# Graph attention: a landed block of gathered rows is announced behind the next block's gathers, and the second half of the attributes is loaded earlier

## The chip, the core and the metric

The kernel runs on one core of one Trainium2 chip. The metric is the device time of one execution in microseconds, from the first to the last instruction and a little around it. An execution with the hardware profiler gives the trace that is read here; it is one execution, and its own time stands beside the median of the timed runs.

## The reference

Two graph layers over 12500 nodes with 256 features and 200000 edges that are sorted by their destination. The change lies in the first one, an attention layer with 8 heads of 32 features. Cut to what matters:

```python
h = (x @ W.T).reshape(n, H, D)
h_src, h_dst = h[src], h[dst]
alpha = einsum('ehd,hd->eh', h_src, a_src) + einsum('ehd,hd->eh', h_dst, a_dst)
enc = relu(edge_attr @ edge_W.T + edge_b).reshape(-1, H, D)
alpha = alpha + sum(enc * h_dst, axis=-1)
alpha = where(alpha >= 0, alpha, 0.2 * alpha)
ex = exp(alpha - segment_max(alpha, dst)[dst])
attn = ex / maximum(segment_sum(ex, dst)[dst], 1e-10)
out = segment_sum(h_src * attn[..., None], dst)
```

The second layer (two graph convolutions with batch norm and a dense layer) is computed in later stages that the change leaves alone.

## The kernel before

The program is a row of stages with a barrier between them: tables of the edges, node features (`h`), attention (`gat_phase`), and the convolutions. Only the attention stage is touched.

**Tiling.** Edges are taken in pairs of two chunks, 256 edges; there are 782 pairs (`PAIRS`). The nodes form 98 tiles of 128. A pair whose edges end in more than one tile is worked on once for each of them; such a piece of work is a unit, and 8 units (`UL`) make one slot. There are 110 slots (`UITERS`), each with 7 or 8 pairs that are new. Slots are pipelined over three steps: in slot s the scores of its own units are computed, those of slot s-1 go through softmax, and the units of slot s-2 are weighted and summed into their tiles. Each engine works through its own list in order, and semaphores tie the lists together.

**Source rows: GpSimd.** The rows `h[src]` come by indirect DMA from a table in HBM (`gat_table`), 128 rows a gather (L1037). Two pairs, that is 4 gathers, make a block (`fill`); there are 391 blocks and a ring of 10 places (`NB`). A block's place is free when the last unit of the block that held it has been weighted by VectorE (`wg_done`, L1296). The counts to wait for lie in a table, from which GpSimd loads registers for 8 blocks at a time (`load_frees`). Each place has its semaphore `rows_in`, which the gathers raise as they land. GpSimd waits for it and counts the block up in `rows_ready` (`announce`, L1023 and L1024), always in the order of the blocks. ScalarE waits for that count before it copies the source scores of a unit (`source`, L1092); TensorE adds the scores when all 8 units of a slot are there (`close`, L1398).

**Per slot loads: SP.** SP issues the loads of a slot in one row (`load`): tile numbers, destination rows of the nodes in four steps of two tiles (`nodes`, `ga_h`), the local ids, the lists for the sums, the edge attributes in two halves (`attrs`, `ga_att`), and seven lists for the scores (`score_lists`). Each waits until the buffer's last reader is done: the second half of the attributes for the eighth encoding matmul of the slot before (`enc_done`, L1370), the score lists for the row maxima of the slot two before (`diff_done`, VectorE L1282), the node steps for the products of the same tiles (`dst_done`). SP works in order, so a load behind a waiting one waits too.

**TensorE** takes a slot in 8 quanta (`quantum`): an encoding matmul (L1370, quanta 0 to 3 read the first half of the attributes, 4 to 7 the second) and six matmuls that spread the node rows over the edges (L1377). They run two quanta ahead of the dots (L1389); the weighted sums of slot s-2 (L1427) stand between them.

Of the kernel before, what the change touches and what calls it, by code (L numbers as in the profile page):

```python
# [46 lines left out]
PAIRS = -(-EDGES // PAIR)  # L47
# [8 lines left out]
PB = 2  # L56
PC = 2 * PB
NB = 10
BLOCKS = -(-PAIRS // PB)
USED = 2 * UL  # L60
# [29 lines left out]
def take_waits(eng, held):  # L90


    eng.sem_inc(held, 1)
# [672 lines left out]
def gat_phase(nc, sb, ps, sem, pair, held, A, const, acc, work, gat_table, h_parts, enc_parts, lists):  # L766
# [9 lines left out]
    ROUND = IG * IR  # L776
    LANES = P // 4
    FREES = 8
# [4 lines left out]
    with ExitStack() as ctx:  # L783
# [123 lines left out]
        with nc.Block() as block:  # L907
            @block.sync
            def _(sp):
# [25 lines left out]
                def tiles_of(x):  # L935
                    u = x.odd()
                    sp.dma_start(stab[u][:, :], AP(unit_table.tensor, x.at() * UL, [[0, 1], [1, UL]])).then_inc(stab_in[u], 16)

                def nodes(x, d, tiles):

                    a = x.at()
                    if not (isinstance(a, int) and a == 0):
                        sp.wait_ge(dst_done, QS * a + 2 * d + 2)
                        take_waits(sp, held)
                    for b in range(2 * d, 2 * d + 2):
                        sp.dma_start(hr[:, b, :, :].rearrange("p n k -> p (n k)"), h_parts[bass.ds(tiles[b] * P, P), :]).then_inc(h_in[d], 16)

                def score_lists(x):

                    m, u = x.at(), x.odd()  # L950
                    if not (isinstance(m, int) and m < 2):
                        sp.wait_ge(diff_done, m)
                        take_waits(sp, held)
                    for j in range(4):
                        sp.dma_start(flags[u][j * LANES:(j + 1) * LANES, :, :].rearrange("p n e -> p (n e)"),
                                     AP(flag_rows.tensor, m * (CH * 3 * P) + j * (3 * P), [[0, HEADS], [4 * 3 * P, CH // 4], [1, 3 * P]])).then_inc(list_in[u], 16)
                    sp.dma_start(pen[u][0:CH, :], AP(pen_rows.tensor, m * (CH * P), [[P, CH], [1, P]])).then_inc(list_in[u], 16)
                    sp.dma_start(lflags[u][:, :], AP(line_rows.tensor, m * LINE, [[0, HEADS], [1, LINE]])).then_inc(list_in[u], 16)
                    sp.dma_start(row_tab[u][0:1, :, :], AP(unit_table.tensor, m * UL + UNITS, [[0, 1], [UNITS, 2], [1, UL]])).then_inc(list_in[u], 16)
# [10 lines left out]
                def load(x, more):  # L970

                    u = x.odd()
                    a = x.at()
                    sp.wait_ge(stab_in[u], 16 * (x.half() + 1))
                    take_waits(sp, held)
                    tiles = registers(stab[u][0:1, :], mybir.EngineType.SP, 0, TILES - 1)
                    if more:
                        tiles_of(Slot(x.i, x.c + 1))
                    nodes(x, 0, tiles)
                    local_ids(x)  # L980
                    if not (isinstance(a, int) and a < 2):
                        sum_lists(Slot(x.i, x.c - 2))
                    attrs(x, 0)
                    nodes(x, 1, tiles)
                    nodes(x, 2, tiles)
                    score_lists(x)
                    nodes(x, 3, tiles)
                    attrs(x, 1)

                tiles_of(Slot(0, 0))  # L990
                sp.dma_start(ew[:, :], enc_parts).then_inc(s_ew, 16)
# [27 lines left out]
            @block.gpsimd  # L1019
            def _(pool):  # L1020
                def announce(v, r):

                    pool.wait_ge(rows_in[v], 16 * PC * (r + 1))  # L1023
                    pool.sem_inc(rows_ready, 1)  # L1024

                def fill(k, r, free, pairs, first=False):

                    v, n = k % NB, k // NB
                    if k % IG == 0:
                        pool.wait_ge(idx_in, 16 * (IR * r + k // IG + 1))  # L1030
                    pool.wait_ge(wg_done, free)
                    take_waits(pool, held)
                    for j in range(2 * pairs):
                        if j == 2 * pairs - 1 and not first:
                            announce((k - 1) % NB, r * (ROUND // NB) + (k - 1) // NB)
                        c = k % ROUND * PC + j
                        pool.indirect_dma_start(G[:, (v * PC + j) * HROW:(v * PC + j + 1) * HROW], None, gat_table,  # L1037
                                                bass.IndirectOffsetOnAxis(idx[:, c:c + 1], 0)).then_inc(rows_in[v], 16)

                nc.gpsimd.memset(grow_f[:, :], 1.0).then_inc(s_perm, 1)  # L1040
                pool.wait_ge(s_perm, 1)
                grown = grow_f[:, :].rearrange("s (j h d) -> s j h d", h=HEADS, d=4)
                nc.gpsimd.affine_select(out=grown, in_=grown, compare_op=ALU.is_equal, fill=0.0, base=0,
                                        pattern=[[-1, 4], [0, HEADS], [-4, 4]], channel_multiplier=1).then_inc(s_perm, 1)
                pool.wait_ge(s_padded, 1)
                nc.gpsimd.memset(of_head[0:HEADS, :], 1.0).then_inc(s_perm, 1)
                pool.wait_ge(s_perm, 3)
                headed = of_head[0:HEADS, :].rearrange("k (j h d) -> k j h d", h=HEADS, d=4)
                nc.gpsimd.affine_select(out=headed, in_=headed, compare_op=ALU.is_equal, fill=0.0, base=0,
                                        pattern=[[0, 4], [-1, HEADS], [0, 4]], channel_multiplier=1).then_inc(s_perm, 1)  # L1050
                pool.sem_inc(rows_ready, READY)
                pool.wait_ge(s_free, 1)
                fill(0, 0, USED, PB, True)
                rounds = (BLOCKS - 1) // ROUND
                with pool.Fori(0, rounds) as i:
                    for k in range(1, ROUND + 1):
                        if k % FREES == 1:
                            regs = load_frees(nc, free_row[0:1, bass.ds(ROUND * i + k, FREES)])
                        fill(k, i, regs[(k - 1) % FREES], PB)
                for k in range(1, BLOCKS - ROUND * rounds):  # L1060
                    b = ROUND * rounds + k
                    if k % FREES == 1:
                        regs = load_frees(nc, free_row[0:1, b:min(b + FREES, BLOCKS)])
                    fill(k, rounds, regs[(k - 1) % FREES], min(PB, PAIRS - b * PB))
                b = BLOCKS - 1
                pool.wait_ge(rows_in[b % NB], 16 * PC * (b // NB) + 32 * (PAIRS - b * PB))
                pool.sem_inc(rows_ready, 1 + (UL * UITERS - TILES) // PB - (PAIRS - 1) // PB)
# [1110 lines left out]
```

## Time and profile before

| what | us |
|---|---|
| median of 3 runs (6788.56 to 6800.89) | 6793.72 |
| profiled execution, its own time | 6807.54 |
| its span, first to last instruction | 6805.7 |
| attention stage in it, first to last gather issued | 304.2 to 2509.6 |

The page of the profile gives each engine's busy time over the whole span. What a change in one stage is worth is read from that stage, with views that are cut to it. In the rows PE is TensorE's matmuls, PEld its weight loads, DVE VectorE, ACT ScalarE, POOL GpSimd and SPq the queue of SyncE, which only issues DMAs. An arrow in brackets names what ended the idle time just before an instruction; "issue" is an engine that waited for nothing the profile shows. POOLq is GpSimd's sequencer, which handles waits and semaphores ahead of the engine.

### The profile page before, as it was taken

How to read it: one execution, taken by the hardware profiler on the slowest of the kernel's cores; microseconds unless marked ns; L12 is line 12 of the kernel's file. 1: busy time of each engine (PE TensorE's matmuls, PEld its weight loads, DVE VectorE, ACT ScalarE, POOL GpSimd, SP SyncE). 2: the span in 40 equal slices, each digit the busy share in tenths (PEclk: the TensorE clock that was granted, in tenths of full speed). 3: DMA queues.
4: the chain of work that ended last, by engine and by line, in shares of the span. 5: the costliest groups of instructions: out<-in, count | busy, mean ns of one | idle time of the engine just before them, and what ended most of it. 6: DMA issues, size and time to landing. Idle time of an engine off the chain costs nothing. (4 is left out here: it accounts for less than half of the span.)

```text
span 6805.7 us, 113516 instructions
## 1 busy us (share of the span) xinstructions
PE 4648.8 (68%) x27409; PEld 3588.3 (53%) x27409; DVE 3624.0 (53%) x11001; ACT 2112.9 (31%) x6088; POOL 4826.0 (71%) x4797
## 2 busy tenths in 40 slices
PE   2699999999999985555555555556666666666655
PEld 2467677667777764444444444445454444455443
DVE  5688888888888887333333333334333333333324
ACT  3577777777777776000000000002000000000001
POOL 2777677777777755777777777773777777777775
PEclk7899999999999998555555555555555555555556
DMA  5777777777777756222222222222111111111115
GB/s 183 247 218 217 217 215 217 213 217 218 216 220 222 215 162 206 53 53 53 53 53 53 53 53 53 53 53 60 34 35 34 34 35 34 35 34 34 33 27 164
DMA packets 518284, 778.47 MB, mean 114 GB/s; under 512 B 144324, under 2 KB 394972, under 8 KB 517481
## 3 DMA queue, kind: packets, MB, share of 16 engines
q0 software_dynamic: 176288, 376.45, 21.5%
q1 hardware_dynamic: 303586, 359.85, 16.6%
q10 hardware_dynamic: 37783, 34.96, 1.6%
q8 instruction: 253, 4.15, 0.2%
q14 instruction: 374, 3.06, 0.1%
HBM read 693.70 MB, written 81.14 MB: 114 GB/s over the span
## 5 line engine op out<-in xcount | busy, mean ns | idle before, releaser
L1736 POOL DMA_INDIRECT c_g<-conv_table,c_idx x3128 | 2969.2, 949 | 1074.7 <-issue 953.0
L1815 PE MATMUL c_sums<-c_g,acc 128*128 x7040 | 1965.2, 439 | 1689.1 <-SPq L1699 1592.3
L1815 PEld LDWEIGHTS c_sums<-c_g,acc 128*128 128x128 f32 x7040 | 1621.2, 321 | 2185.8 <-issue 2175.0
L1037 POOL DMA_INDIRECT acc<-gat_table,ga_idx x1564 | 1598.2, 1022 | 612.7 <-issue 450.3
L1779 DVE TENSOR_TENSOR acc<-acc,c_sums 128x128 f32 (+1 forms) x1760 | 447.7, 254 | 2657.6 <-PE c_sums L1815 2435.8
L1427 PE MATMUL ga_sums<-ga_wg,ga_S 128*128 128x265 f32 x3520 | 917.4, 404 | 23.8 <-DVE ga_wg L1296 18.8
L1764 DVE TENSOR_SCALAR acc<-iota_row,c_dcol 128x128 f32<-128x128 f32 x3520 | 805.6, 322 | 1.5 <-issue 0.7
L1427 PEld LDWEIGHTS ga_sums<-ga_wg,ga_S 128*128 128x128 f32 x3520 | 642.7, 192 | 189.8 <-DVE ga_wg L1296 55.0
L1377 PE MATMUL ga_dstp<-ga_oht,ga_h 128*128 128x256 bf16 x5280 | 729.1, 275 | 8.5 <-DVE ga_prod L1229 8.3
L1229 DVE SCALAR_TENSOR_TENSOR ga_prod<-acc,ga_a_dst,ga_dstp 128x512 f32<-128x512 f32 x880 | 621.4, 735 | 114.1 <-ACT acc L1075 104.3
L1920 ACT COPY acc<-t_tp 128x512 f32<-128x512 f32 (+1 forms) x25 | 14.4, 576 | 1992.8 <-PE t_tp L1938 1992.8
L1109 ACT ACTIVATE ga_S<-iota_row,ga_dcol 128x128 f32<-128x128 f32 x1760 | 607.5, 395 | 62.3 <-issue 62.0
L1377 PEld LDWEIGHTS ga_dstp<-ga_oht,ga_h 128*128 128x128 bf16 x5280 | 518.9, 99 | 176.1 <-issue 17.8
L1075 ACT ACTIVATE acc<-ga_encp 128x512 f32<-128x512 f32 x880 | 511.7, 582 | 237.0 <-PE ga_encp L1370 220.0
L1296 DVE TENSOR_TENSOR ga_wg<-acc,ga_wt 128x528 f32<-128x528 f32 x880 | 582.4, 704 | 0.5
L1112 ACT ACTIVATE ga_S<-ga_S,iota_row 128x256 f32<-128x256 f32 x880 | 447.3, 508 | 28.6
L1306 DVE TENSOR_TENSOR acc<-acc,ga_sums 128x265 f32 x880 | 376.3, 428 | 137.7 <-DVE acc L1306 66.0
L1601 ACT ACTIVATE fc_ys<-acc,y_norm 128x128 f32 (+1 forms) x98 | 48.2, 492 | 1267.7 <-PE fc_op L1622 1267.7
L1370 PE MATMUL ga_encp<-ga_att,ga_ew 128*128 128x512 bf16 x880 | 338.2, 384 | 70.8 <-DMA ga_att<-attr_rows 70.1
L1389 PE MATMUL ga_raw<-ga_prod,ga_mask 128*32 128x128 f32 x7040 | 285.0, 280 | 3.0 <-DVE acc L1233 3.0
L1622 PE MATMUL fc_op<-fc_w,fc_turned 128*128 128x256 f32 x392 | 228.8, 688 | 0.0
L1389 PEld LDWEIGHTS ga_raw<-ga_prod,ga_mask 128*32 128x32 f32 x7040 | 166.2, 109 | 96.7 <-issue 96.2
(252 smaller groups left out, 3698.4 us busy)
## 6 DMA issues: line engine op xcount, KB each, us to landing
ga_h<-h_parts SPq DMA_DIRECT2D x880, 192.0 KB
ga_dl<-dl_rows SPq DMA_DIRECT2D x110, 512.0 KB
c_g<-conv_table,c_idx POOLq DMA_INDIRECT x3128, 2.5
acc<-gat_table,ga_idx POOLq DMA_INDIRECT x1564
h_parts<-h_split SPq DMA_DIRECT2D x14, 1344.0 KB, 5.2
gat_table<-h_out SPq DMA_DIRECT2D x14, 952.0 KB, 6.5
x_rows<-md_x SPq DMA_DIRECT2D x14, 896.0 KB, 7.0
fc_x<-x_rows ACTq DMA_DIRECT2D x98, 128.0 KB, 2.0
```

The source lines that it names most:

```text
L1037: pool.indirect_dma_start(G[:, (v * PC + j) * HROW:(v * PC + j + 1) * HROW], None, gat_table, bass.IndirectOffsetOnAxis(idx[:, c:c + 1], 0 ...
L1075: nc.scalar.activation(enc[r], enc_p[r][:, :], ACT.Relu).then_inc(relu_done, 1)
L1109: last = nc.scalar.activation(S[b % 4][:, j, :], iota_row[:, :], ACT.Abs, scale=-1.0, bias=dcol[u][:, 2 * b + j:2 * b + j + 1])
L1229: nc.vector.scalar_tensor_tensor(prod[k % QD], enc[r], a_dst[:, r:r + 1], dst_p[r][:, :], ALU.add, ALU.mult).then_inc(prod_done, 1)
L1296: nc.vector.tensor_tensor(wg[b % 2][:, :, 0:S0].rearrange("p j (h d) -> p j h d", d=HCOLS), rows, spread(wt[u][:, lane_of(2 * b):P], [[LAN ...
L1377: last = nc.tensor.matmul(dst_p[r][:, b * PAIR:(b + 1) * PAIR], hr[:, 2 * d + b, k, c * P:(c + 1) * P], oht[d][:, b * PAIR:(b + 1) * PAIR] ...
L1389: last = nc.tensor.matmul(raw[j * LANES:(j + 1) * LANES, :], mask[:, at:at + LANES], prod[q % QD][:, j * P:(j + 1) * P], start=q == 0, sto ...
L1427: last = nc.tensor.matmul(sums[b % 2][:, 0:WROW], S[b % 4][:, j, :], wg[b % 2][:, j, :], start=j == 0, stop=j == 1)
L1736: pool.indirect_dma_start(G[:, c % (2 * SLOTS), :], None, table, bass.IndirectOffsetOnAxis(idx[:, c:c + 1], 0)).then_inc(rows_in[c // 2 % ...
L1764: last = nc.vector.tensor_scalar(S[:, u * CH + c, :], iota_row[:, :], dcol[u][:, c:c + 1], None, ALU.is_equal)
L1779: nc.vector.tensor_tensor(t, t, sums[:, b % R, 0:width], ALU.add).then_inc(add_done, 1)
L1815: last = nc.tensor.matmul(sums[:, b % R, 0:width], S[:, u * CH + 2 * b + j, :], flat[:, bass.ds(slots[b] * (2 * width) + j * width, width) ...
```

## The change

Two moves, no instruction of work added or dropped.

In `load` the second half of the attributes moves from the end of the row to the place behind the third node step, ahead of the score lists and the last node step. In `fill` the announcement of a landed block moves: block k-1 was announced ahead of the last gather of block k, and now block k-2 is announced ahead of the first gather of block k, thus behind all gathers of block k-1. The first two blocks are gathered without an announcement, the loops begin at block 2, the registers for 8 blocks are loaded ahead of blocks 2, 10, 18 and so on, and one announcement is added behind the loops for the block that is left.

```diff
                     attrs(x, 0)
                     nodes(x, 1, tiles)
                     nodes(x, 2, tiles)
+                    attrs(x, 1)
                     score_lists(x)
                     nodes(x, 3, tiles)
-                    attrs(x, 1)
...
                 def fill(k, r, free, pairs, first=False):
-                    v, n = k % NB, k // NB
+                    v = k % NB
+                    if not first:
+                        announce((k - 2) % NB, r * (ROUND // NB) + (k - 2) // NB)
                     if k % IG == 0:
                         pool.wait_ge(idx_in, 16 * (IR * r + k // IG + 1))
                     pool.wait_ge(wg_done, free)
                     take_waits(pool, held)
                     for j in range(2 * pairs):
-                        if j == 2 * pairs - 1 and not first:
-                            announce((k - 1) % NB, r * (ROUND // NB) + (k - 1) // NB)
                         c = k % ROUND * PC + j
...
                 fill(0, 0, USED, PB, True)
-                rounds = (BLOCKS - 1) // ROUND
+                fill(1, 0, USED, PB, True)
+                rounds = (BLOCKS - 2) // ROUND
                 with pool.Fori(0, rounds) as i:
-                    for k in range(1, ROUND + 1):
-                        if k % FREES == 1:
+                    for k in range(2, ROUND + 2):
+                        if k % FREES == 2:
...
+                announce((BLOCKS - 2) % NB, (BLOCKS - 2) // NB)
                 b = BLOCKS - 1
```

GpSimd before, the first blocks of the stage. A semaphore's name here is that of the first stage that used its number: `un_lines_ready`, `un_pen_ready` and so on are the `rows_in` of the ring's places 0, 1 and on; `ga_wg_done` is the wait for a free place.

```order
L1037 DMA acc<-gat_table,ga_idx 128x272 [waits ga_wg_done,un_end_in,un_lanes_in]
L1037 DMA acc<-gat_table,ga_idx 128x272 x3
L1055 UNCONDITIONAL_BRANCH
L1055 ISA
L1651 TENSOR_LOAD ga_free
L1037 DMA acc<-gat_table,ga_idx 128x272 [waits ga_wg_done]
L1037 DMA acc<-gat_table,ga_idx 128x272 x2
L1023 ISA
L1037 DMA acc<-gat_table,ga_idx 128x272 [waits un_lines_ready]
L1037 DMA acc<-gat_table,ga_idx 128x272 [waits ga_wg_done]
L1037 DMA acc<-gat_table,ga_idx 128x272 x2
L1037 DMA acc<-gat_table,ga_idx 128x272 [waits un_pen_ready]
```

GpSimd now, the same place.

```order
L1037 DMA acc<-gat_table,ga_idx 128x272 [waits ga_wg_done,un_end_in,un_lanes_in]
L1037 DMA acc<-gat_table,ga_idx 128x272 x3
L1037 DMA acc<-gat_table,ga_idx 128x272 [waits ga_wg_done]
L1037 DMA acc<-gat_table,ga_idx 128x272 x3
L1056 UNCONDITIONAL_BRANCH
L1056 ISA
L1653 TENSOR_LOAD ga_free
L1023 ISA
L1037 DMA acc<-gat_table,ga_idx 128x272 [waits un_lines_ready,ga_wg_done]
L1037 DMA acc<-gat_table,ga_idx 128x272 x3
L1037 DMA acc<-gat_table,ga_idx 128x272 [waits un_pen_ready,ga_wg_done]
```

The wait for a landing has moved from a block's fourth gather to the first gather of the block after it, where it stands together with the wait for a free place; the register load stands ahead of it.

SP's queue, one load inside the loop, as a difference (minus: before, plus: now).

```order
 L946 ISA
 L946 DMA ga_h<-h_parts 128x768
+L924 ISA [waits ga_enc_done]
+L924 DMA ga_att<-attr_rows 27x1x1024
 L955 ISA [waits ga_diff_done]
 L955 DMA ga_flags<-flag_rows 32x1x384
```

The attribute load and its wait for `ga_enc_done` now stand ahead of the wait for `ga_diff_done`; before, they were the last rows of the load, behind the last node step.

## Rows read from the trace of the kernel before

**Rows 1.** Busy time by stretch: PE, PEld, DVE, ACT, POOL; granted clock, DMA share, GB/s.

```profile
430.00:2500.00 2070.00, 1915.20 (x16741) 1455.80 (x16740) 1814.45 (x4133) 1588.71 (x4757) 1500.86 (x1470) 0.99 0.73 217
```

**Rows 2.** Groups by line, whole run: shapes and count | busy us, mean ns | idle before.

```profile
L1037 POOL DMA_INDIRECT acc<-gat_table,ga_idx x1564 | 1598.2, 1022 | 612.7 <-issue 450.3 <-DMA acc<-gat_table,ga_idx 100.2 <-DVE ga_wg L1296 57.7
...
L1370 PE MATMUL ga_encp<-ga_att,ga_ew 128*128 128x512 bf16 x880 | 338.2, 384 | 70.8 <-DMA ga_att<-attr_rows 70.1 <-DVE ga_prod L1229 0.2
...
L1092 ACT COPY ga_ssrc<-acc 128x16 f32 x880 | 158.7, 213 | 125.9 <-POOLq L1024 116.7 <-issue 7.9 <-POOLq L1067 0.6
...
L1398 PE MATMUL ga_raw<-ident,ga_ssrc 128*128 128x128 f32 x220 | 53.5, 326 | 80.7 <-ACT ga_ssrc L1092 80.3
```

**Rows 3.** One line, the gathers (L1037): durations; what ended the idle time (us, times).

```profile
L1037 POOL DMA_INDIRECT acc<-gat_table,ga_idx x1564: 945/949/2520, 304.2 to 2509.6; - x196
...
  issue: 450.3, 1395
  DMA acc<-gat_table,ga_idx: 100.2, 119
  DVE ga_wg L1296: 57.7, 49
```

**Rows 4.** GpSimd's timeline, moments of the stage: start, duration, instruction, idle before.

```profile
304.21 1.01 POOL L1037 DMA_INDIRECT acc<-gat_table,ga_idx  x1 [4.51 <-DVE ga_free L1645]
305.52 0.94 POOL L1037 DMA_INDIRECT acc<-gat_table,ga_idx  x1 [0.30 <-issue]
...
314.64 0.95 POOL L1037 DMA_INDIRECT acc<-gat_table,ga_idx  x1 [1.90 <-DMA acc<-gat_table,ga_idx]
...
362.58 0.95 POOL L1037 DMA_INDIRECT acc<-gat_table,ga_idx  x1 [1.52 <-DVE ga_wg L1296]
...
449.00 1.07 POOL L1037 DMA_INDIRECT acc<-gat_table,ga_idx  x1 [1.10 <-issue]
...
2409.10 0.95 POOL L1037 DMA_INDIRECT acc<-gat_table,ga_idx  x1 [2.39 <-DVE ga_wg L1296]
...
2476.96 0.95 POOL L1037 DMA_INDIRECT acc<-gat_table,ga_idx  x1 [1.01 <-issue]
...
2493.24 0.95 POOL L1037 DMA_INDIRECT acc<-gat_table,ga_idx  x1 [2.04 <-DMA acc<-gat_table,ga_idx]
```

**Rows 5.** One line, the closing matmul (L1398): durations, first and last start.

```profile
L1398 PE MATMUL ga_raw<-ident,ga_ssrc x220: 275/347/553, 332.8 to 2515.3; 128*128 128x128 f32 x110
```

**Rows 6.** Timeline around 1338 us: gathers (POOL) and a source copy (ACT).

```profile
1335.13 0.95 POOL L1037 DMA_INDIRECT acc<-gat_table,ga_idx  x1 [1.14 <-DMA acc<-gat_table,ga_idx]
...
1338.20 0.22 ACT L1092 COPY ga_ssrc<-acc 128x16 f32 x1 [1.56 <-POOLq L1024]
...
1339.29 0.95 POOL L1037 DMA_INDIRECT acc<-gat_table,ga_idx  x1 [0.30 <-issue]
```

**Rows 7.** One line, the entry of GpSimd's loop (L1055): first and last start.

```profile
L1055 POOLq MOVE  x1: 29/29/29, 305.4 to 305.4; - x1
```

**Rows 8.** Timeline of one load: SP's DMA issues (SPq), encoding matmuls (PE).

```profile
868.28 2.55 SPq L946 DMA_DIRECT2D ga_h<-h_parts  x4
...
871.04 0.38 PE L1370 MATMUL ga_encp<-ga_att,ga_ew 128*128 128x512 bf16 x1
...
874.24 3.91 SPq L955 DMA_DIRECT2D ga_flags<-flag_rows  x4
...
880.31 1.76 SPq L946 DMA_DIRECT2D ga_h<-h_parts  x2
...
882.33 0.79 SPq L924 DMA_DIRECT2D ga_att<-attr_rows  x1
...
886.45 0.39 PE L1370 MATMUL ga_encp<-ga_att,ga_ew 128*128 128x512 bf16 x1 [2.45 <-DMA ga_att<-attr_rows]
...
890.90 0.38 PE L1370 MATMUL ga_encp<-ga_att,ga_ew 128*128 128x512 bf16 x1
```

**Rows 9.** SP's waits in the stage, longest: us in total, times, longest.

```profile
SPq L93 <- DVE ga_t L1282: 283.8, 105, 6.8
```

More of the change, by code:

```diff
@@ L1053, in _ @@
                 fill(0, 0, USED, PB, True)
-                rounds = (BLOCKS - 1) // ROUND
+                fill(1, 0, USED, PB, True)
+                rounds = (BLOCKS - 2) // ROUND
                 with pool.Fori(0, rounds) as i:
-                    for k in range(1, ROUND + 1):
-                        if k % FREES == 1:
+                    for k in range(2, ROUND + 2):
+                        if k % FREES == 2:
                             regs = load_frees(nc, free_row[0:1, bass.ds(ROUND * i + k, FREES)])
-                        fill(k, i, regs[(k - 1) % FREES], PB)
-                for k in range(1, BLOCKS - ROUND * rounds):
+                        fill(k, i, regs[(k - 2) % FREES], PB)
+                for k in range(2, BLOCKS - ROUND * rounds):
                     b = ROUND * rounds + k
-                    if k % FREES == 1:
+                    if k % FREES == 2:
                         regs = load_frees(nc, free_row[0:1, b:min(b + FREES, BLOCKS)])
-                    fill(k, rounds, regs[(k - 1) % FREES], min(PB, PAIRS - b * PB))
+                    fill(k, rounds, regs[(k - 2) % FREES], min(PB, PAIRS - b * PB))
+                announce((BLOCKS - 2) % NB, (BLOCKS - 2) // NB)
                 b = BLOCKS - 1
```

## The prediction

> **What bounds the kernel now.** I read the page's slices first: the change touches one stage only, the attention stage, from about 304 to 2510 us. In its middle TensorE is busy for 1915 of 2070 us at a granted clock of 0.99, thus at the 2.4 GHz level [rows 1]. That looks like a TensorE bound, but two idle times stand out in the groups by line [rows 2]: 70.8 us ahead of the encoding matmul (L1370), nearly all until an attribute load has landed, and 80.7 us ahead of the matmul that closes a slot (L1398), until ScalarE has copied the source scores. ScalarE in turn sat idle for 116.7 us until GpSimd's announcement (L1024).
>
> So the next thing to read is GpSimd, and its account changes the picture. Its 1564 gathers take 1598.2 us and the idle time ahead of them 612.7 us, together 2210.9 us, which is the whole stretch from 304 to 2510. A gather takes 949 ns in the median and the next one starts 0.30 us later [rows 3, 4], a pitch of 1.253 us, and 1564 x 1.253 = 1960 us are the part that no order of waits removes. 1598.2 - 1564 x 0.949 = 114 us are gathers that ran longer. The other 136 us are idle time beyond 0.304 us. The profile names three releasers for it [rows 3], but which gather of its block it stands ahead of tells more. In GpSimd's timeline [rows 4] 102 stretches stand ahead of a block's fourth gather, where the code waits for the landing of the block before (first and last: 314.64 and 2493.24): 86 us over the plain gap. 33 stand ahead of the first gather of every eighth block, where the registers with the free counts are loaded (449.00 and 2476.96): 35 us. Only 7 others stand ahead of a first gather, where the ring must be free (362.58 and 2409.10): 9 us. The start has 4 us, scattered ones 2. Thus GpSimd hardly ever waits for the consumers; the consumers wait for GpSimd, and it sets the pace. TensorE is close behind: 109 slots from 332.8 to 2515.3 us [rows 5] are 20.02 us each, and without the two waits above (0.64 and 0.73 us a slot) they would be 18.65.
>
> **Part 1, the announcement.** Moved are one wait and one increment for each of 390 blocks; no gather is added or dropped. The wait for block k-1 stood ahead of the fourth gather of block k, and now stands behind it, ahead of the first gather of block k+1. The engine reaches that point one gather, 1.25 us, later, so a stall of x becomes x - 1.25. Of the 102 stalls 23 are larger than that and leave 7 us; if the free wait and the hand-over behind the announcement cost another 0.3 us, 17 us. I take 12 (bounds 7 and 17): **74 us gone** out of 86. What is now queued behind the wait is the ring wait and all four gathers of the next block, which matters only for those 23.
>
> The register loads move too: they now stand ahead of an announcement whose block is nearly always down, instead of behind a gather that was itself held by a landing. With two gathers still queued on the engine while they run, I take 33 of 35 us as gone (bounds 0 and 35).
>
> What could be lost is the time of the announcement itself, which now also stands behind the fourth gather. It is the issuing sequencer that announces, and it runs ahead of the engine: at 1338.20 ScalarE starts, released by the announcement of the block whose last gather ran from 1335.13 to 1336.08, while the third gather of the next block starts only at 1339.29 [rows 6]. So there the landing, 2.1 us, set the announcement, not the place in the queue. How far ahead does it run? At 305.4 the sequencer is already at the loop's entry, behind four gathers of which the first has just ended and the second starts at 305.52 [rows 4, 7]: three gathers ahead. With that depth the fourth gather is handed over when the first of its block ends, 1.25 us after the block before, still sooner than the 2.1 us of a landing. Cost: zero as a value; if the depth were two, it would be up to 1.1 us an announcement (1338.20 against 1339.29), the slower rival below.
>
> The 114 us of longer gathers I leave as they are (0 to +16 us, if they came from more gathers being in flight, one seventh more than now). The Trainium skill, page "SBUF — State Buffer", section "SBUF: two separate sides", has GpSimd write its descriptors through a port pair that VectorE can lock; VectorE's work is unchanged, and by that rule the 114 us stay too. No row here tells the two readings apart.
>
> **Part 2, the attribute load.** Now SP issues the node loads 1 and 2 (868.28 to 870.83), then waits for VectorE's row maxima, issues the score lists from 874.24 on, node load 3 at 880.31 and the second half of the attributes only at 882.33; TensorE needs it 4.1 us later and stands for 2.45 us [rows 8]. That wait for VectorE is 283.8 us in 105 loads, 2.7 us each [rows 9]. In the new order the load's own condition, the eighth encoding matmul of the slot before (it starts at 871.04, takes 0.38), is met inside that wait; the issue of 0.78 us ends at about 872.3, ahead of 874.24. The attributes come some 10.8 us sooner and take 4.1 us to land, so the 70.8 us go to about zero. The score lists start when they did, so does node load 3: issued at 880.31, needed by the seventh quantum at 890.90. What hides the added step is SP's wait; without it every load would begin 0.78 us later.
>
> **The sum.** GpSimd: 2211 - 74 - 33 = 2104 us. TensorE has 1.37 us a slot to give and GpSimd asks for 107 / 110 = 0.97, so GpSimd still sets the pace, 19.1 against 18.65, and the attribute wait alone would give nothing more: it is what lets TensorE follow. With the two this close the ring runs full more often: the 9 us of ring waits and the slots in which TensorE is the slower one together I put at +27 us (bounds 10, about what they cost now, and 60, half of the gain). Net 107 - 27 = **80 us**. The profiled execution took 6807.5 us (span 6805.7), so it would take 6727.5; it lay 13.8 us over the median of 6793.7, which becomes **6714 us**. Outside the stage nothing changes.
>
> **Rivals.**
> Ring and TensorE take it back: 18.65 us leaves out that TensorE's other waits, for VectorE (busy 1814 of 2070 us [rows 1]), grow when slots tighten. Then 15 to 55 us are gained, 6739 to 6779. For it: four engines are over 0.72 busy, in a fixed order; against it: only 9 us of ring waits now.
> Landings grow: if a gather in flight more made each landing one pitch, 1.25 us, later, all 74 us would be back and 33 - 27 = 6 us be left, 6788, no difference. For it: two landings in the rows already stall the gather by 1.6 and 1.7 us [rows 4]; against it: the bytes are the same and the DMA engines are 0.73 busy [rows 1]. The Trainium skill, page "DMA: Bandwidth & Descriptors", section "Issuing engines are not separate DMA queues", speaks for this rival: what SP and GpSimd issue interleaves on the same 16 engines.
> More than forecast: GpSimd's 107 us without any new wait, and the longer gathers fewer: 105 to 125 us gained, 6669 to 6689.
> Slower: the sequencer gets only two gathers ahead, the last announcement of each slot comes up to 1.25 us later, and as the ring closes through it every slot is that much longer: 110 x 1.25 = 138 - 107 = 31 us slower, 6825. It decides from the point where the announcement misses the landing by more than 0.97 us a slot. Against it stand the three gathers of [rows 7].
> That the change does not do what it says is excluded for the load by the order of SP; for the announcement it is the last rival.
>
> **How the numbers follow.** Forecast (55 to 105 us, 6689 to 6739) 0.50; ring and TensorE 0.22; no difference 0.11; more 0.09; slower 0.08. A change under 0.2% (13.6 us) cannot be told from none: faster 0.81, same 0.11, slower 0.08. The range takes the forecast, the ring's case and part of the higher gain: 6672 to 6778.
>
> **What would show it.** Idle time ahead of fourth gathers gone and under 20 us of landing waits in all; L1370 waiting for the attributes under 5 us; GpSimd's account near 2105 plus ring waits of 10 to 60 us, put down to VectorE's L1296; SP's attribute load between node load 2 and the score lists. It is wrong if ScalarE's wait for the announcement grows over 116.7 us, if the gathers' mean rises over 1022 ns, or if TensorE's waits for VectorE take up what it was given.

## The result and the profile after

| | before | after |
|---|---|---|
| median of the timed runs | 6791.14 us (6784.62 to 6800.89, 4 runs) | 6691.89 us (6689.82 to 6702.95, 4 runs) |
| profiled execution, its span | 6807.54, 6805.7 us | 6691.95, 6690.0 us |
| ratio, 95% interval | | 0.9857, 0.984 to 0.9874 |

The change takes 99 us off; 80 were forecast. In the profile after, the line numbers from L1055 on are larger by 1 or 2 than before (L1370 is now L1372). Its page lacks the records of 220 encoding matmuls (x660 instead of x880, the same two of every eight); the weight loads of the same line are all there (x880), so they ran. The groups by line, as in [rows 2]:

```profile
L1037 POOL DMA_INDIRECT acc<-gat_table,ga_idx x1564 | 1556.3, 995 | 549.6 <-issue 443.0 <-DVE ga_wg L1298 67.8 <-DMA acc<-gat_table,ga_idx 34.1
...
L1429 PE MATMUL ga_sums<-ga_wg,ga_S 128*128 128x265 f32 x3520 | 903.3, 399 | 54.4 <-DVE ga_wg L1298 40.9 <-issue 13.1
...
L1372 PE MATMUL ga_encp<-ga_att,ga_ew 128*128 128x512 bf16 x660 | 251.9, 382 | 0.0
...
L1094 ACT COPY ga_ssrc<-acc 128x16 f32 x880 | 155.9, 212 | 55.9 <-POOLq L1024 47.9 <-issue 7.3
...
L1372 PEld LDWEIGHTS ga_encp<-ga_att,ga_ew 128*128 128x128 bf16 x880 | 107.1, 122 | 17.8 <-DMA ga_att<-attr_rows 7.5 <-issue 0.9 <-ACT acc L1077 0.2
...
L1400 PE MATMUL ga_raw<-ident,ga_ssrc 128*128 128x128 f32 x220 | 52.9, 322 | 32.9 <-ACT ga_ssrc L1094 30.5 <-issue 2.0
```

GpSimd's account, busy plus idle, is 1556.3 + 549.6 = 2105.9 us against 2210.9: **105 us of the gain lie here**. The spans of the two profiled executions differ by 115.7 us, the medians by 99; the 11 us that lie outside the stage are within what executions of one kernel differ by (6784.62 to 6800.89 before). The gathers by themselves, as in [rows 3], and the closing matmul, as in [rows 5]:

```profile
L1037 POOL DMA_INDIRECT acc<-gat_table,ga_idx x1564: 944/947/2522, 304.1 to 2404.4; - x196
...
  issue: 443.0, 1421
  DVE ga_wg L1298: 67.8, 54
  DMA acc<-gat_table,ga_idx: 34.1, 88
```

```profile
L1400 PE MATMUL ga_raw<-ident,ga_ssrc x220: 275/347/552, 332.5 to 2410.7; 128*128 128x128 f32 x110
```

A slot is now (2410.7 - 332.5) / 109 = 19.07 us, against 20.02. The middle of the stage, as in [rows 1], and SP's waits, as in [rows 9]:

```profile
430.00:2400.00 1970.00, 1878.49 (x16558) 1438.94 (x16763) 1807.78 (x4139) 1592.70 (x4760) 1462.61 (x1472) 1.00 0.76 228
```

```profile
SPq L93 <- DVE ga_t L1284: 145.6, 94, 4.0
...
SPq L93 <- PE ga_encp L1372: 59.0, 72, 4.2
```

VectorE is busy for 1807.78 of 1970 us, 0.92 (before 0.88). In SP's order the second attribute load now stands behind node load 2, and its issue ends before the score lists start, as in [rows 8]:

```profile
882.41 2.81 SPq L946 DMA_DIRECT2D ga_h<-h_parts  x4
885.48 0.78 SPq L924 DMA_DIRECT2D ga_att<-attr_rows  x1
887.41 3.41 SPq L955 DMA_DIRECT2D ga_flags<-flag_rows  x4
```

SP now stands 59.0 us in all for that load's own condition, the encoding matmul, and then 145.6 us for VectorE's row maxima: together 205 us where it stood 283.8 us for the maxima alone.

For the sum I sorted the gathers of each trace by their place in the block, and counted what each took over 0.948 us and its idle time over 0.304 us (the prediction took 0.949 us, so its 114 us are 115.5 here):

```
us of the stage                          before   after
long gathers                              115.5    73.6
idle ahead of fourth gathers (landing)     86       0
ahead of first: landing                     -       7.3   (10 times)
ahead of first: register loads             35       3.5   (10 times)
ahead of first: the ring (weighting)        9      51.4   (43 times)
other, start included                       7      12.0
```

After, the first gathers are sorted by the releaser that the profile names, and the line between the ring and the register loads is not sharp: where the registers are loaded stand 4 of the 10 stretches of their row (1.9 us) and 4 of the ring's 43 (8.9 us); before, 11 of the 33 there were put down to the weighting as well. By place alone the register loads keep 10.8 us, and the ring rose from 9 to 42. Two rows of this table did not go as forecast: the ring waits rose by 42 (33 by place alone), and the long gathers fell by 42.

### The profile page after: what moved, and what is told of

It reads as the page before. It is cut to its first block and busy times, and to the rows that moved or that the text cites. A ratio compares the mean times of both kernels' runs of the same rounds, so it can differ in the third digit from the quotient of the medians.

```text
span 6690.0 us, 113296 instructions
## 1 busy us (share of the span) xinstructions
PE 4622.4 (69%) x27189; PEld 3580.1 (54%) x27409; DVE 3617.7 (54%) x11001; ACT 2115.2 (32%) x6088; POOL 4774.3 (71%) x4797
## 5 line engine op out<-in xcount | busy, mean ns | idle before, releaser
L1037 POOL DMA_INDIRECT acc<-gat_table,ga_idx x1564 | 1556.3, 995 | 549.6 <-issue 443.0
L1429 PE MATMUL ga_sums<-ga_wg,ga_S 128*128 128x265 f32 x3520 | 903.3, 399 | 54.4 <-DVE ga_wg L1298 40.9
L1429 PEld LDWEIGHTS ga_sums<-ga_wg,ga_S 128*128 128x128 f32 x3520 | 634.4, 190 | 222.0 <-DVE ga_wg L1298 105.6
L1231 DVE SCALAR_TENSOR_TENSOR ga_prod<-acc,ga_a_dst,ga_dstp 128x512 f32<-128x512 f32 x880 | 614.6, 733 | 34.8 <-ACT acc L1077 27.8
L1372 PE MATMUL ga_encp<-ga_att,ga_ew 128*128 128x512 bf16 x660 | 251.9, 382 | 0.0
```

What stands on the lines that cost most here:

```text
L1231: nc.vector.scalar_tensor_tensor(prod[k % QD], enc[r], a_dst[:, r:r + 1], dst_p[r][:, :], ALU.add, ALU.mult).then_inc(prod_done, 1)
L1429: last = nc.tensor.matmul(sums[b % 2][:, 0:WROW], S[b % 4][:, j, :], wg[b % 2][:, j, :], start=j == 0, stop=j == 1)
```

## The experiments

The theory on entering them was the prediction's: GpSimd's account sets the pace, the announcement gives the gain, and the attribute load only lets TensorE follow. The rivals: the two parts add up by themselves; the announcement's place costs nothing or something; and TensorE or VectorE, not GpSimd, holds the changed kernel.

**The announcement alone.** The changed kernel with the load put back:

```
                     nodes(x, 2, tiles)
-                    attrs(x, 1)
                     score_lists(x)
                     nodes(x, 3, tiles)
+                    attrs(x, 1)
```

> The announcement moved, the attribute load left at the end of each load. Theory A (GpSimd sets the pace, TensorE is close behind and needs its attribute wait taken away to follow): GpSimd's waits for landings and register loads go from 121 us to about 10, but TensorE keeps about 0.6 us a slot of attribute wait (18.65 + 0.64 = 19.3 us a slot against GpSimd's 19.1), so the ring runs full more often, ring waits 60 to 100 us, and 40 to 65 us are gained over the kernel before: 6726 to 6751. Theory B (TensorE alone sets the pace, GpSimd's waits were slack): under 15 us gained. Theory C (GpSimd alone sets it): the whole 99 us.

Measured: 6734.48 us (6733.73 to 6736.43), ratio 0.9915, 0.9901 to 0.9929; 59 us gained. Its groups by line:

```profile
L1037 POOL DMA_INDIRECT acc<-gat_table,ga_idx x1564 | 1583.4, 1012 | 557.4 <-issue 451.9 <-DVE ga_wg L1298 74.3 <-DMA acc<-gat_table,ga_idx 26.6
...
L1372 PE MATMUL ga_encp<-ga_att,ga_ew 128*128 128x512 bf16 x880 | 337.9, 384 | 90.7 <-DMA ga_att<-attr_rows 86.1 <-DVE ga_prod L1231 4.2
```

That is theory A's 40 to 65 us; B and C are out. The landing stalls are down to 5.5 us, as with both parts, but TensorE now waits 86.1 us for attributes (0.78 us a slot, 0.6 expected), the ring waits are 58 (60 to 100 expected), and the account is 2140.8.

**The attribute load alone.** The kernel before with the load moved:

```
                     nodes(x, 2, tiles)
+                    attrs(x, 1)
                     score_lists(x)
                     nodes(x, 3, tiles)
-                    attrs(x, 1)
```

> The attribute load moved, the announcement left ahead of the fourth gather. Theory A: the 70 us of attribute waits go, but GpSimd's account stays at about 2190 us, so TensorE waits that much longer for the source scores (80 to about 130 us) and 0 to 20 us are gained: 6771 to 6791. Theory B: 55 to 75 us gained, waits for the source scores unchanged. Theory C: nothing, within 5 us.

Measured: 6785.17 us (6779.53 to 6798.24), ratio 0.9992, 0.9983 to 1.0001: no difference that can be told. Theory B is out; A and C both allow it.

```profile
L1370 PE MATMUL ga_encp<-ga_att,ga_ew 128*128 128x512 bf16 x880 | 338.6, 385 | 7.3 <-DMA ga_att<-attr_rows 7.2
...
L1398 PE MATMUL ga_raw<-ident,ga_ssrc 128*128 128x128 f32 x220 | 54.8, 332 | 104.1 <-ACT ga_ssrc L1092 88.5 <-issue 15.3
```

Of the 70.8 us of attribute wait 63.5 went, and 23.4 of them come back in the same rows at the closing matmul (80.7 to 104.1), since TensorE still waits for what GpSimd announces. So the load gives nothing that can be told alone, and 6734.48 - 6691.89 = 43 us behind the announcement: the parts do not add (59, and 9 that cannot be told from none, against 99).

**The announcement two gathers later.** It asks what lateness costs, for the slower rival:

```
-                    if not first:
-                        announce((k - 2) % NB, r * (ROUND // NB) + (k - 2) // NB)
...
                     for j in range(2 * pairs):
+                        if j == 2 and not first:
+                            announce((k - 2) % NB, r * (ROUND // NB) + (k - 2) // NB)
```

> As the changed kernel, but the announcement of block k-2 stands ahead of the third gather of block k, two gathers (2.5 us) later. It asks what a late announcement costs. With the sequencer three gathers ahead of the engine the announcement comes at 3.75 us after the block's last gather at the earliest, against landings of 2 to 3 us, so about 1 to 1.5 us later for most blocks. If that lies on the path (the price of the prediction's slower rival, 1.25 us for each of 110 slots): 60 to 140 us slower than the changed kernel. If only the slots in which TensorE waits for the source scores feel it (30 of 110): 20 to 50 us slower. If lateness is free because the ring has slack: within 13 us of the changed kernel.

Measured: 6762.7 us (6756.77 to 6764.35), ratio 0.9953, 0.9939 to 0.9966; 71 us slower than the changed kernel, 0.65 us a slot, in the 60 to 140 of lateness on the path.

```profile
L1037 POOL DMA_INDIRECT acc<-gat_table,ga_idx x1564 | 1555.2, 994 | 610.9 <-issue 453.0 <-DVE ga_wg L1298 147.3 <-DMA acc<-gat_table,ga_idx 5.8
...
L1094 ACT COPY ga_ssrc<-acc 128x16 f32 x880 | 156.6, 212 | 124.6 <-POOLq L1024 114.3 <-issue 10.0
...
L1400 PE MATMUL ga_raw<-ident,ga_ssrc 128*128 128x128 f32 x220 | 53.0, 324 | 91.1 <-ACT ga_ssrc L1094 86.0 <-issue 5.1
```

ScalarE's wait for the announcement goes from 47.9 to 114.3 us and the ring waits to 147.3 - 90 x 0.304 = 120. The chain of the slower rival is real: a late announcement holds ScalarE, TensorE, VectorE and through the ring GpSimd. How late it is can be read from the traces, if a block's landing is taken as the end of its last DMA packet (48 a gather, in order of start): the announcement came 0.44 us behind the landing in the median before (mean 0.55), 0.49 us after (mean 0.70), and 2.73 us here. So the place that the change chose costs some 0.15 us an announcement, and the next two gathers cost the rest; where between them it begins to hurt was not tried.

**Half of a block may start earlier.** In the changed kernel all four gathers wait until both pairs of a ring slot have been weighted. Here the first two wait for one weighting less (its lines lie 3 further down again):

```
-    link(nc.vector.tensor_scalar(free_f[:, :], free_f[:, :], float(USED + 1), None, ALU.add))
+    link(nc.vector.tensor_scalar(free_f[:, :], free_f[:, :], float(USED + 1 - less), None, ALU.add))
...
                     for j in range(2 * pairs):
+                        if j == 2 and not first:
+                            pool.wait_ge(wg_done, free + 1)
+                            take_waits(pool, held)
```

> As the changed kernel, but the wait for a free place is split: the first two gathers of a block wait for one weighting fewer (their pair's place is free by then), the last two for the full count. It asks whether the ring's 51 us of waits now hold GpSimd back on the path. If they do: ring waits fall under 25 us, 10 to 30 us faster than the changed kernel (6662 to 6682). If TensorE and VectorE now set the pace in the slots where the ring is full: ring waits fall, and the time stays within 10 us, since GpSimd only gets further ahead.

Measured: 6680.55 us (6669.06 to 6682.62), ratio 0.9829, 0.9816 to 0.9843; 11 us under the changed kernel, and no run of the one reaches a run of the other. It is the fastest run that computes the whole reference.

```profile
L1040 POOL DMA_INDIRECT acc<-gat_table,ga_idx x1564 | 1559.9, 997 | 528.9 <-issue 444.8 <-DVE ga_wg L1301 52.3 <-DMA acc<-gat_table,ga_idx 26.6
...
L1097 ACT COPY ga_ssrc<-acc 128x16 f32 x880 | 152.1, 212 | 16.6 <-POOLq L1024 12.7 <-issue 3.5
```

The idle time put down to the weighting falls from 67.8 to 52.3 and the account to 2088.8; ScalarE's wait falls from 47.9 to 12.7. Over the plain gap of 0.304 us the ring waits fall from 51.4 to 31 us, not under the 25 that were expected. So the ring waits of the changed kernel lay on its path at least in part: 20 us fewer of them, 11 us gained.

**Half of the gathers.** Does GpSimd set the pace of the changed kernel at all?

```
-                    for j in range(2 * pairs):
+                    for j in range(0, 2 * pairs, 2):
```

(with the landing counts halved and the buffer zeroed once)

> The changed kernel with the second and fourth gather of every block left out (782 gathers issued of 1564; the waits for landed rows count two a block; the buffer is zeroed once at the start by VectorE, about 11 us): half of the gathered rows are not this kernel's. Everything else, the announcements and the register waits too, is as in the changed kernel. GpSimd then needs about 980 us of 2100, so it waits for the ring almost always and sets nothing. Theory A (in the changed kernel GpSimd, with the ring behind it, still sets the pace, with TensorE and VectorE close): the stage falls to TensorE's and VectorE's own pace, 18.65 us a slot where the changed kernel shows 19.07, some 50 us (30 to 70) faster than the changed kernel. Rival B (TensorE and VectorE already set it, GpSimd's ring waits only follow from them): 0 to 15 us faster, less the 11 of the zeroing.

Measured: 6655.77 us (6653.39 to 6656.93), 39 us under the changed kernel's 6695.03 on the same chip. The first gather starts 11.7 us later for the zeroing, so the work itself is some 51 us faster. The gathers and the closing matmul of this kernel, one line each:

```profile
L1037 POOL DMA_INDIRECT acc<-gat_table,ga_idx x782: 944/947/2657, 315.8 to 2358.0; - x196
...
  DVE ga_wg L1298: 1099.1, 361
```

```profile
L1400 PE MATMUL ga_raw<-ident,ga_ssrc x220: 275/311/442, 339.1 to 2368.9; 128*128 128x128 f32 x110
```

A slot is (2368.9 - 339.1) / 109 = 18.62 us: the 18.65 that the prediction took for TensorE's own pace, here measured with GpSimd waiting for the ring for half of its time (1099.1 us). Not all of it is TensorE's own: its summing matmul waits 46.0 us here, nearly all for VectorE's weighting. So in the changed kernel GpSimd and its ring still hold 19.07 - 18.62 = 0.45 us a slot, and TensorE and VectorE stand right behind. The gathers of this kernel were hardly ever long: 3.8 us in all over 782 x 0.948. That led to the last four.

**The changed kernel again**, for how far its rows differ from profile to profile:

> The changed kernel once more, unchanged, beside the two that follow, so that their times stand next to its own on one chip, and to see how far rows of one kernel differ from profile to profile. In its first profile the 1564 gathers took 73.6 us more than 1564 times 0.948 us, the first gathers of blocks waited 51.4 us (43 times) for VectorE's weighting, and the stage ran from 304.1 to 2404.4. Theory A (the gathers' lengths hang on what runs beside them, and so on the change): 65 to 85 us again, against 115.5 in the profile before. Rival B (lengths wander from one execution to the next): another figure, anywhere from 70 to 120. Time: 6680 to 6705.

Measured: 6695.03 us (6693.2 to 6697.6), ratio 0.9857, 0.984 to 0.9875. The long gathers cost 70.8 us (73.6 in the first profile), the ring waits 56.3 (51.4). So the changed kernel's figure repeats within 3 us, and a difference of 42 is not that wandering; of the kernel before there is one profile.

**Attribute loads of one row.** Perhaps these transfers lengthen the gathers:

```
-                    sp.dma_start(att[k][0:PARTS * n, :], ...
+                    if isinstance(a, int) and a < 2: ... (as before)
+                    else:
+                        sp.dma_start(att[k][0:1, :], ...
```

> The changed kernel with each attribute load from the third slot on cut to one row of 9 (the same number of loads at the same places in SyncE's order, a ninth of their bytes; the attributes that are encoded are then mostly those of the first slots). Asks why gathers of more than 0.948 us cost 115.5 us before, 90.8 with only the attribute load moved, 100.8 with only the announcement moved, and 73.6 with both. Theory A (attribute transfers that run beside the gathers lengthen them): the excess falls from 73.6 to below 50, and the time by 10 to 30 us. Rival B (it is something else, VectorE's work or the node transfers, which hold nearly all of SyncE's bytes): the excess stays between 65 and 85 and the time within 10 us of the changed kernel's.

The loads shrank more than was expected, from 54 KB to 2 KB each, one row of 27. Measured: 6687.13 us (6684.03 to 6691.14), 8 us under the changed kernel on the same chip, long gathers 72.6 us. Rival B: the attribute transfers are not the cause.

**What the long gathers have in common** can be read from the traces. Two moments of the profile after, in time order (start, duration, instruction):

```profile
530.74 1.30 DVE L1298 TENSOR_TENSOR ga_wg<-acc,ga_wt 128x528 f32<-128x528 f32 x2
531.36 1.50 POOL L1037 DMA_INDIRECT acc<-gat_table,ga_idx  x1 [0.30 <-issue]
...
1329.65 0.95 POOL L1037 DMA_INDIRECT acc<-gat_table,ga_idx  x1 [0.31 <-issue]
1329.69 1.32 DVE L1298 TENSOR_TENSOR ga_wg<-acc,ga_wt 128x528 f32<-128x528 f32 x2
1330.93 0.60 DVE L1224 TENSOR_SCALAR ga_oht<-ga_dl,part_id 128x512 bf16<-128x512 bf16 x2
1331.18 0.94 POOL L1037 DMA_INDIRECT acc<-gat_table,ga_idx  x1 [0.59 <-DVE ga_wg L1298]
```

VectorE weights two units in two instructions of 704 ns, the second beginning some 0.1 us before the first ends, so that the two take 1.32 us. The gather of 531.36 starts when the second has just begun, and ends at 532.86, 0.82 us after the pair's end at 532.04. The one of 1329.65 starts 0.04 us before a pair and keeps 0.95. Over all gathers, by how long before the gather the pair began (to the nearest 100 ns; eight of the rows):

```
pair began, ns before  |  before: gathers, mean excess us  |  after: gathers, mean excess us
 900                   |   15, 0.29                        |    9, 0.28
 800                   |   30, 0.39                        |   31, 0.37
 700                   |   74, 0.52                        |   19, 0.53
 600                   |   20, 0.06                        |   91, 0.07
 300                   |   36, 0.28                        |   23, 0.28
 200                   |   35, 0.37                        |   46, 0.35
 100                   |   20, 0.48                        |   11, 0.46
   0                   |  107, 0.03                        |  124, 0.00
```

The price at a given offset is the same in both kernels: what is left of the instruction that ran when the gather began, less about 0.12 us. In the kernel before, the 253 gathers that began in a weighting and took over 0.1 us longer all end 0.818 to 0.830 us after that weighting does; they hold 97.6 of the 115.5 us. What differs is how often each offset occurs. At 700 ns 74 gathers lost 38 us before, and 19 lose 10 after; at 600 ns, where the gather gets in between the two instructions, there are 91 in place of 20, and they lose 6 in place of 1. These two rows alone hold 23 of the 42 us. With half of the gathers, where most blocks are released by a weighting's end, none begins in one.

The Trainium skill, page "SBUF — State Buffer", section "Who interferes with whom", says that a VectorE instruction with two SBUF inputs contends with a GpSimd instruction that reads SBUF, and that the one issued first keeps the port pair that they share for its whole instruction while the other waits. The weighting has two SBUF inputs, and for gathers that begin in one the trace agrees; with the product L1231, one of whose inputs lies in PSUM, 498 gathers of the profile after that began while it ran lost nothing (-0.4 us in all). The other way round no wait shows: weightings that began 0.5 to 0.7 us behind a gather's start took 0.70 us as ever (100 of them before).

**The weighting with one input**, twice:

```
-  nc.vector.tensor_tensor(wg..., rows, spread(wt[u][:, lane_of(2 * b):P], ...), ALU.mult)
+  nc.vector.tensor_scalar(wg..., rows, 0.03125, None, ALU.mult)
```

> The changed kernel with VectorE's weighting (880 instructions of 704 ns, gathered rows times weights, both in SBUF) made a product of the gathered rows and one constant: the same rows in, the same tile out, but one SBUF input in place of two (the weights are left out). In the traces of before and after a gather is long almost only where it starts while such an instruction runs, and then it ends later by what was left of that instruction; where VectorE runs an operation of two inputs of which one lies in PSUM, gathers keep 0.948 us. Theory A (a VectorE instruction with two SBUF inputs keeps GpSimd from SBUF until it ends): with one input the gathers that start in a weighting keep 0.948 us, and the excess over 1564 times 0.948 us falls from 71 to 74 us to some 15 (10 to 25; the other two-input instructions remain). If the instruction itself takes as long as before, the stage gets some 15 to 40 us shorter, TensorE and VectorE being close behind; if it is faster, VectorE has more room and it is up to 60. Rival B (it is the gathered rows that are read while others are written, or VectorE's traffic as such): the gathers that start in a weighting stay long, in proportion to its duration, and the excess stays at 50 or more if that duration does.

Measured: 6646.49 us (6640.46 to 6654.37), ratio 0.9794, 0.9778 to 0.981. The instruction and the gathers, groups by line:

```profile
L1037 POOL DMA_INDIRECT acc<-gat_table,ga_idx x1564 | 1529.9, 978 | 529.8 <-issue 439.5 <-DVE ga_wg L1298 45.0 <-DMA acc<-gat_table,ga_idx 40.8
...
L1298 DVE TENSOR_SCALAR ga_wg<-acc 128x528 f32 x880 | 356.4, 447 | 0.5
```

The instruction got faster, 447 ns, so the excess of 47.2 us decides nothing: 149 gathers that began in one were long, by 0.17 us each (26 us in all), less than before because less of it was left; all of these end 0.81 to 0.83 us after the weighting does, as before. The second form takes the same elements with a stride:

```
+  wg....rearrange("p j (h d) -> p j d h", d=HCOLS), rows.rearrange("p j h d -> p j d h")
```

> The kernel of the run before (weighting by one constant, one SBUF input, the weights left out) with the same elements taken with a stride between them instead of side by side, so that VectorE should not run it in its faster form: there the instruction took 447 ns instead of 704, gathers that started in one still waited about 150 ns, and the excess was 47 us, 26 of it in weightings, so that its two theories were not told apart. Theory A, refined (gathers wait for VectorE instructions with two SBUF inputs, or with one in the faster form; with one input in the plain form they don't): the instruction takes 650 ns or more, gathers that start in one keep 0.948 us (excess under 5 us in all there), and the whole excess falls to 10 to 25 us. The time against the changed kernel then shows what the long gathers cost it: 10 to 40 us faster. Rival B (gathers wait for whatever reads the gathered rows, or for VectorE's traffic in SBUF as such): at 650 ns or more the excess in weightings is back at 50 or more, and the time at the changed kernel's, within 10 us. If the instruction is still under 500 ns, nothing is told.

Measured: 6707.61 us (6692.06 to 6714.2), ratio 0.9854, 0.9837 to 0.9872, which is the changed kernel's 0.9857.

```profile
L1037 POOL DMA_INDIRECT acc<-gat_table,ga_idx x1564 | 1564.6, 1000 | 542.0 <-issue 467.3 <-DVE ga_wg L1298 43.1 <-DMA acc<-gat_table,ga_idx 27.1
...
L1298 DVE TENSOR_SCALAR ga_wg<-acc 128x528 f32 x880 | 557.8, 701 | 0.5
```

At 701 ns the excess is 81.9 us and the time the changed kernel's. The total looks like rival B, but other gathers pay:

```
the gather begins                        |  before: gathers, excess us  |  here: gathers, excess us
in a weighting                           |   449, 99.3                  |   341, 18.2
0.25 to 0.55 us ahead of a pair          |    67,  0.6                  |    81, 47.5
```

One of the second kind:

```profile
552.37 1.77 POOL L1037 DMA_INDIRECT acc<-gat_table,ga_idx  x1 [0.30 <-issue]
...
552.82 1.20 DVE L1298 TENSOR_SCALAR ga_wg<-acc 128x528 f32 x2
```

It is under way when the pair begins and ends at 554.14, 0.12 us after the pair; most of the long ones here end 0.12 us after a weighting does. The weighting is held too: a pair's first takes 0.80 us on average where it begins 0.5 to 0.7 us behind a gather's start (205 of them), and 0.66 where it begins 0.9 us or more behind. The refined theory A (one input in the plain form lets gathers through) is not borne out: 61 gathers that began 0.1 to 0.4 us into the first weighting of a pair still lost 13 us, what was left of it less some 0.15 us. That gathers which began in a weighting lost less in sum is a matter of offsets again: 202 of the 341 began just ahead of the second weighting and got in between the two. Rival B has the sum and the time right, but its 50 us in weightings are 18.2. So it is shown that gathers pay for this instruction in each of its three forms, and that the strided form also holds gathers that are already under way. Which property of it holds them stays open, as no row tells in which mode VectorE ran, and so does what shifted the offsets between before and after, for which nothing was run.

## Why the prediction was right, and where it wasn't

**The bound.** That GpSimd's account sets the pace before, with TensorE close behind, held: taking attribute waits from TensorE alone moved nothing (0.9992), taking stalls from GpSimd alone gave 59 us, and with half of the gathers the slots run at 18.62 us against the 18.65 worked out. The busiest engine by its share, TensorE, was not the one to speed up first.

**Part 1.** Landing stalls: 86 to 12 forecast (bounds 7 and 17 left), 7 measured. Register loads: 35 to 2 forecast, 3.5 measured, or 10.8 by place alone. Announcement at no cost: it comes 0.49 us behind the landing in the median, 0.44 before, and the wait of ScalarE fell from 116.7 to 47.9 us; the price of real lateness, 71 us, shows two gathers further on.

**Part 2.** The attribute wait was to go to about zero, under 5 us. It is 7.5 us ahead of the weight load (79.5 there before; 11.6 in the changed kernel's second profile), of which 6.3 stand ahead of the first encoding matmul of all, at 310.5 us, where no slot before gives cover. That it gives nothing alone and lets TensorE follow behind part 1 held; behind part 1 it is worth 43 us, for which the prediction had no figure.

**The failed step: the long gathers.** "The 114 us of longer gathers I leave as they are (0 to +16 us)". They fell by 42. The argument was that VectorE's work is unchanged; it is, but what a gather pays depends on where it begins in a weighting, and the change moved that. Leaving any gain out of the forecast's own term (it stood only in a rival, at 0.09) was the mistake: a term that depends on the offset of two engines can go either way when one of them is re-timed. That VectorE can hold GpSimd, as cited there, is what the rows show; the conclusion that the 114 us stay did not follow from it. That they would fall, and by 42, was not foreseen, and so far the total owes something to luck.

**The mis-sized step: the ring.** Ring waits and slots with TensorE the slower one were put at +27 us together (bounds 10 and 60). The ring waits alone rose by 42 us (9 to 51; 33 by place alone). TensorE's idle time ahead of the summing matmul, mostly for VectorE's weighting, rose from 23.8 us to 54.4 (L1429 above); its row before:

```profile
L1427 PE MATMUL ga_sums<-ga_wg,ga_S 128*128 128x265 f32 x3520 | 917.4, 404 | 23.8 <-DVE ga_wg L1296 18.8 <-issue 4.4
```

That is the ring-and-TensorE rival at work, in part. The sign held and 42 lies inside the bounds, but the value was too small. The sum also counts 9 us twice: the ring waits of the kernel before are already in the 2211 from which it starts, and again in the 27 and in its lower bound ("10, about what they cost now"). Read as a total, 27 would have been a rise of 18, and the sum 89 us gained.

**The sum.** Forecast for the account: -74 - 33 + 27 = -80. Measured: -79 of landing stalls, -31.5 of register loads, +42 of ring waits and +5 of scattered idle make -63; the long gathers make it -105. By this account the gain would have been some 63 us without the step that failed, still in the forecast's 55 to 105; no run shows that, as shorter gathers can turn into longer ring waits. The errors had opposite signs: the ring took 15 us more than forecast, and the long gathers gave 42 that were not in it. "GpSimd's account near 2105 plus ring waits of 10 to 60" came out as 2105.9 with 51 us of ring waits already inside it.

**The rivals.** Landings did not grow by a pitch of 1.25 us: from the end of a block's last gather to the end of its last packet it is 2.43 us in the mean before and 2.58 after. The Trainium skill, page "DMA: Bandwidth & Descriptors", section "Issuing engines are not separate DMA queues", says that what SP and GpSimd issue interleaves on the same engines; what the change made of that is no more than those 0.15 us, at a DMA share of 0.76 (0.73 before). The gain above the forecast ("without any new wait, and the longer gathers fewer") had half of its condition: the gathers were fewer, the new waits came.

## What to carry to other kernels

Sort the stalls of the pacing engine by their place in its loop, not by the releaser that the profile names: 102 stalls ahead of one gather in four and 33 ahead of one in 32 stood at places from which a wait could be moved, and they went from 121 us to 11, or to 18 by place alone. A wait that moves behind one more instruction is nearly free while the landing, and not the place in the queue, still sets the announcement (0.49 us behind it); a trial with it put still later shows what it costs once that ends (2.73 us behind, 71 us slower). Two fixes on two close engines don't add: alone 59 us and none that can be told, together 99.

## What was not expected of the hardware

A gather's instruction on GpSimd, 0.948 us undisturbed, is longer by some 0.5 us when it begins just behind the start of one of VectorE's weightings of 704 ns, and by nothing when it begins 0.04 us before one. A shift of 0.1 us between the engines (74 gathers at an offset of 700 ns to 19, and 20 at 600 ns to 91) goes with 23 us less of long gathers, a fifth of what the account lost. An instruction of the same length, 701 ns, that takes one input with a stride also holds gathers that are already under way 0.25 to 0.55 us when it begins (81 lost 47.5 us; with two inputs 67 lost 0.6), and is itself held by gathers, 0.80 us in place of 0.66. Weighting by a constant with one input ran in 447 ns in place of 704, and took some 43 us off the changed kernel (ratio 0.9794 against 0.9857), though GpSimd set the pace before; VectorE was 0.92 busy by then, and the gathers lost 26 us less as well (47.2 against 73.6), so which of the two gave it is not told apart.
